# Attention row sums: from elementwise additions on VectorE to narrow TensorE matmuls with ones

### What does this kernel compute?

```python
Q, K, V = (heads(W_Q), heads(W_K), heads(W_V))          # B, 16 heads, S, 64
scores = jnp.einsum('bhqd,bhkd->bhqk', Q, K) / D_HEAD ** 0.5
scores = scores + causal                                  # -inf above the diagonal
probs = jax.nn.softmax(scores, axis=-1)
out = jnp.einsum('bhqk,bhkd->bhqd', probs, V)
```

### What was edited?

VectorE's running sum and fold are gone, and so is GpSimd's work: VectorE takes over the cast of the second half. TensorE multiplies the high and low parts with 32 columns of which all rows are ones: four narrow matmuls for each pair, each on its own strip of 32 columns of the array and so into its own 32 partitions of the sums' PSUM tile. They are issued for two pairs at a time. At the end of a block ScalarE copies the 128 partitions of partial sums to SBUF, and a float32 matmul with a matrix that picks rows 0, 32, 64 and 96 adds them. The split parts get six buffers instead of four, freed by the row sums, and the steps of a block's end are placed three to seven pairs after its last one.

```diff
+            e.memset(quarter[:, 0:32], 1.0)
+            e.memset(quarter[:, 32:128], 0.0)
...
-        ph = [T(f"ph{i}", [128, 1024], BF16) for i in range(4)]
-        pl = [T(f"pl{i}", [128, 1024], BF16) for i in range(4)]
-        psum = [T(f"sm{i}", [128, 1024]) for i in range(2)]
+        ph = [T(f"ph{i}", [128, 1024], BF16) for i in range(6)]
+        pl = [T(f"pl{i}", [128, 1024], BF16) for i in range(6)]
+        ssum = T("ssum", [128, 512])
...
+            def part_sums(n):
+                h, w, m = pairs[n]
+                g, c0 = h * 4 + w, first_col(w, m)
+                if m == 0 and g >= 2:
+                    e.wait_ge(a_lr, g - 1)
+                for i, (buf, j) in enumerate(((ph, 0), (ph, 1), (pl, 0), (pl, 1))):
+                    moving = buf[n % 6][:, j * 512 + c0:j * 512 + 512]
+                    if m == 0 and i == 0:
+                        ins = e.matmul(sum_ps(g)[:, c0:512], quarter[:], moving, start=True, stop=False,
+                                       skip_group_check=True)
+                    else:
+                        ins = e.matmul(sum_ps(g)[i * 32:i * 32 + 32, c0:512], quarter[:, 0:32], moving,
+                                       start=False, stop=(m == 4 * w + 3), tile_position=(0, i * 32),
+                                       skip_group_check=True)
+                return ins
+
             def row_sums(g):
                 e.wait_ge(a_ss, g + 1)
-                if g >= 2:
-                    e.wait_ge(a_lr, g - 1)
-                e.matmul(sum_ps(g), ones128[:, 0:64], psum[g % 2][:, 0:512], start=True, stop=True).then_inc(a_r, 1)
+                e.matmul(sum_ps(g)[0:64, :], first32[:, 0:64], ssum[:], start=True, stop=True).then_inc(a_r, 1)
...
-            for n, (h, w, m) in enumerate(pairs):
+            for n in range(len(pairs) + 6):
                 if n + 2 < len(pairs):
                     scores(n + 2)
-                if n >= 2:
+                if 0 <= n - 2 < len(pairs):
                     values(n - 2)
-                    hv, wv, mv = pairs[n - 2]
-                    if mv == 1 and hv * 4 + wv >= 1:
-                        row_sums(hv * 4 + wv - 1)
+                    if n % 2 == 1:
+                        part_sums(n - 3)
+                        part_sums(n - 2).then_inc(a_ps, 1)
+                if n - 5 in ended:
+                    row_sums(ended[n - 5])
...
             def high(n):
-                if n >= 4:
-                    e.wait_ge(a_o, n - 3)
+                if n >= 6:
+                    e.wait_ge(a_ps, (n - 6) // 2 + 1)
...
+            def sums(g):
+                e.wait_ge(a_ps, (last[(g // 4, g % 4)] + 1) // 2)
+                if g >= 1:
+                    e.wait_ge(a_r, g)
+                e.activation(out=ssum[:], in_=sum_ps(g), func=AF.Copy).then_inc(a_ss, 1)
...
         def dve(e):
             def parts(n):
-                if m == 0:
-                    e.tensor_copy(out=psum[g % 2][:], in_=p32[n % 3][:]).then_inc(a_s0, 1)
-                else:
-                    e.wait_ge(a_s0, n)
-                    e.tensor_add(out=cols(psum[g % 2], w, m), in0=cols(psum[g % 2], w, m),
-                                 in1=cols(p32[n % 3], w, m)).then_inc(a_s0, 1)
+                e.tensor_copy(out=ph[n % 6][:, 512 + c0:1024],
+                              in_=p32[n % 3][:, 512 + c0:1024]).then_inc(a_h1, 1)
...
-            def sums(g):
-                e.tensor_add(out=psum[g % 2][:, 0:512], in0=psum[g % 2][:, 0:512],
-                             in1=psum[g % 2][:, 512:1024]).then_inc(a_ss, 1)
...
-        def pool(e):
-                e.tensor_copy(out=ph[n % 4][:, 512 + c0:1024],
-                              in_=p32[n % 3][:, 512 + c0:1024]).then_inc(a_h1, 1)
```

More of the change, by code:

```diff
@@ L106, in build_program @@
     iota_p_c = const("iota_p_c", np.arange(128).reshape(128, 1))
+    first32_c = const("first32_c", np.broadcast_to((np.arange(128) % 32 == 0)[:, None], (128, 64)))
     tokno_c = const("tokno_c", np.arange(NT)[None, :] * 128 + np.arange(128)[:, None] + 1)
@@ L114, in build_program @@
     idb = A("idb", [128, 128], BF16)
+    first32 = A("first32", [128, 64], F32)
+    quarter = A("quarter", [128, 128], BF16)
     bg_sb = A("bg_sb", [128, D], F32)
@@ L141, in phase_consts @@
                   (ones128, ones_c), (before128, before_c), (iota_c, iota_c_c),
-                  (steps, steps_c), (iota_s, iota_s_c), (iota_p, iota_p_c), (tokno, tokno_c)]
+                  (steps, steps_c), (iota_s, iota_s_c), (iota_p, iota_p_c), (tokno, tokno_c), (first32, first32_c)]
         def sp(e):
@@ L972, in phase_attention @@
         a_s, a_p, a_h0, a_h1, a_pl = [sem("a_" + n) for n in ("s", "p", "h0", "h1", "pl")]
-        a_s0, a_o, a_ss = [sem("a_" + n) for n in ("s0", "o", "ss")]
+        a_o, a_ps, a_ss = sem("a_o"), sem("a_ps"), sem("a_ss")
         a_r, a_lr, a_rc, a_ol, a_os, a_at = [sem("a_" + n) for n in ("r", "lr", "rc", "ol", "os", "at")]
@@ L978, in phase_attention @@
         number = {u: n for n, u in enumerate(pairs)}
+        ended = {n: h * 4 + w for n, (h, w, m) in enumerate(pairs) if m == 4 * w + 3}
         last = {(h, w): number[(h, w, 4 * w + 3)] for h in range(H) for w in range(4)}
@@ L990, in sum_ps @@
         def sum_ps(g):
-            return PS[3][0:64, (g % 2) * 512:(g % 2) * 512 + 512]
+            return PS[3][:, (g % 2) * 512:(g % 2) * 512 + 512]
         def sp(e):
@@ L1045, in values @@
                     o = out_ps(g)[:, c0:512]
-                    e.matmul(o, v, ph[n % 4][:, j * 512 + c0:j * 512 + 512], start=(m == 0 and j == 0),
+                    e.matmul(o, v, ph[n % 6][:, j * 512 + c0:j * 512 + 512], start=(m == 0 and j == 0),
                              stop=False, skip_group_check=True)
-                    ins = e.matmul(o, v, pl[n % 4][:, j * 512 + c0:j * 512 + 512], start=False,
+                    ins = e.matmul(o, v, pl[n % 6][:, j * 512 + c0:j * 512 + 512], start=False,
@@ L1061, in pe @@
                 if n + 2 < len(pairs):
                     scores(n + 2)
-                if n >= 2:
+                if 0 <= n - 2 < len(pairs):
                     values(n - 2)
-                    hv, wv, mv = pairs[n - 2]
-                    if mv == 1 and hv * 4 + wv >= 1:
-                        row_sums(hv * 4 + wv - 1)
-            values(len(pairs) - 2)
-            values(len(pairs) - 1)
-            row_sums(H * 4 - 1)
+                    if n % 2 == 1:
+                        part_sums(n - 3)
+                        part_sums(n - 2).then_inc(a_ps, 1)
@@ L1077, in exps @@
                     e.wait_ge(a_pl, n - 2)
-                    e.wait_ge(a_s0, n - 2)
                     e.wait_ge(a_h0, n - 2)
@@ L1087, in high @@
                 e.wait_ge(a_p, n + 1)
-                if n >= 4:
-                    e.wait_ge(a_o, n - 3)
-                e.activation(out=ph[n % 4][:, c0:512], in_=p32[n % 3][:, c0:512],
+                if n >= 6:
+                    e.wait_ge(a_ps, (n - 6) // 2 + 1)
+                e.activation(out=ph[n % 6][:, c0:512], in_=p32[n % 3][:, c0:512],
                              func=AF.Copy).then_inc(a_h0, 1)
+            def sums(g):
[3 more added lines that the diff above has]
+                e.activation(out=ssum[:], in_=sum_ps(g), func=AF.Copy).then_inc(a_ss, 1)
             def finish(g):
@@ L1096, in finish @@
                     e.wait_ge(a_rc, g)
-                e.activation(out=lnr[:], in_=sum_ps(g), func=AF.Ln).then_inc(a_lr, 1)
+                e.activation(out=lnr[:], in_=sum_ps(g)[0:64, :], func=AF.Ln).then_inc(a_lr, 1)
                 e.wait_ge(a_o, last[(g // 4, g % 4)] + 1)
@@ L1107, in act @@
             exps(0)
-            for n, (h, w, m) in enumerate(pairs):
+            for n in range(len(pairs) + 7):
                 if n + 1 < len(pairs):
                     exps(n + 1)
[L1111 to L1114, removed]
+                if n < len(pairs):
+                    high(n)
+                if n - 3 in ended:
+                    sums(ended[n - 3])
+                if n - 6 in ended:
+                    finish(ended[n - 6])
         def dve(e):
@@ L1119, in parts @@
                 e.wait_ge(a_p, n + 1)
-                if n >= 4:
-                    e.wait_ge(a_o, n - 3)
-                g = h * 4 + w
-                if m == 0:
-                    if g >= 2:
-                        e.wait_ge(a_r, g - 1)
-                    e.tensor_copy(out=psum[g % 2][:], in_=p32[n % 3][:]).then_inc(a_s0, 1)
-                else:
-                    e.wait_ge(a_s0, n)
-                    e.tensor_add(out=cols(psum[g % 2], w, m), in0=cols(psum[g % 2], w, m),
-                                 in1=cols(p32[n % 3], w, m)).then_inc(a_s0, 1)
+                if n >= 6:
+                    e.wait_ge(a_ps, (n - 6) // 2 + 1)
+                c0 = first_col(w, m)
+                e.tensor_copy(out=ph[n % 6][:, 512 + c0:1024],
+                              in_=p32[n % 3][:, 512 + c0:1024]).then_inc(a_h1, 1)
```

(21 more changed lines are left out.)

### Where does the old version spend its time?

The page is one execution under the profiler, slowest core; times in us unless marked ns, Lnnn a source line. Parts: engine busy times, 40 slices in busy tenths (PEclk is TensorE's granted clock), DMA queues, the critical chain, the costliest instruction groups (busy, mean ns, idle before and its releaser), DMA issues.

```text
span 4441.5 us, 55837 instructions; the slowest of 8 cores (4398.4 to 4441.5 us)
## 1 busy us (share of the span) xinstructions
PE 3767.5 (85%) x16636; PEld 1786.7 (40%) x16636; DVE 2505.5 (56%) x2892; ACT 1495.8 (34%) x2137; POOL 1223.4 (28%) x1166
## 2 busy tenths in 40 slices
PE   7999889997899999987777777777777789798897
PEld 3444444443455555542323232223232234344443
DVE  3566633333522222218999999999999940144332
ACT  1233211111311111115666666666666620011111
POOL 0000035553000000004344444434444410000454
PEclk8899989998999999999999999999999999899898
DMA  4465545443422222112211111111111012210564
GB/s 156 143 188 173 167 126 161 145 151 114 160 72 67 67 67 72 58 57 90 54 29 29 30 29 29 29 30 42 45 29 29 1 38 77 107 34 27 180 205 124
DMA packets 117064, 381.17 MB, mean 86 GB/s; under 512 B 44576, under 2 KB 45216, under 8 KB 96288
## 3 DMA queue, kind: packets, MB, share of 16 engines
q0 software_dynamic: 80288, 217.21, 14.6%
q1 hardware_dynamic: 36480, 160.39, 12.7%
HBM read 485.43 MB, written 116.39 MB: 136 GB/s over the span
## 4 chain that ended last, share of the span: by engine, by line
PE 56%; DVE 17%; issue 12%; DMA 5%; ACT 5%; POOL 3%; DVEq 1%; ACTq 1%; POOLq 0%; SPq 0%; another core or an unknown queue 0%
PE ps L293 16%; DVE asm L1129 8%; DVE apl L1133 7%; PE ps L1201 5%; PE ps L339 4%; PE ps L341 4%; PE ps L340 4%; PE ps L758 4%; PE ps L759 4%; PE ps L757 4%; PE ps L740 2%; PE ps L742 2%; PE ps L741 2%; ACT aph L1090 2%; ACT ap L1081 2%
## 5 line engine op out<-in xcount | busy, mean ns | idle before, releaser
L1170 POOL CAST aph<-ap 128x512 bf16<-128x512 f32 (+3 forms) x640 | 714.8, 1120 | 892.7 <-ACT ap L1081 827.7
L1081 ACT ACTIVATE ap<-ps,sconst 128x1024 f32<-128x1024 f32 (+3 forms) x640 | 629.7, 984 | 568.1 <-DVE apl L1133 468.8
L1133 DVE TENSOR_TENSOR apl<-ap,aph 128x1024 bf16<-128x1024 f32 (+3 forms) x640 | 749.4, 1171 | 35.0 <-ACT aph L1090 20.4
L1129 DVE TENSOR_TENSOR asm<-asm,ap 128x1024 f32<-128x1024 f32 (+3 forms) x576 | 670.7, 1164 | 0.8
L1046 PE MATMUL ps<-aph,av 128*128 128x512 bf16 (+3 forms) x1280 | 438.3, 350 | 233.3 <-DVE apl L1133 226.8
L1026 PE MATMUL ps<-aqh,ak 128*128 128x512 bf16 (+3 forms) x1280 | 445.6, 351 | 209.5 <-ACT ap L1081 182.0
L293 PE MATMUL ps<-fawg,faxT 128*128 128x512 f32 x1024 | 473.1, 623 | 0.0
L1031 PE MATMUL ps<-aql,ak 128*128 128x512 bf16 (+3 forms) x1280 | 445.4, 351 | 0.0
L1048 PE MATMUL ps<-apl,av 128*128 128x512 bf16 (+3 forms) x1280 | 439.0, 351 | 0.0
L1090 ACT ACTIVATE aph<-ap 128x512 bf16<-128x512 f32 (+3 forms) x640 | 356.4, 557 | 0.0
L1026 PEld LDWEIGHTS ps<-aqh,ak 128*128 128x128 bf16 x1280 | 124.3, 97 | 485.7 <-issue 431.8
(11 more groups left out here) (223 smaller groups left out, 5626.7 us busy)
## 6 DMA issues: line engine op xcount, KB each, us to landing
fawe<-we_rows SPq DMA_DIRECT2D x32, 1024.0 KB, 8.6
we_d<-fawe POOLq DMA_DIRECT2D x32, 1024.0 KB, 12.2
faxt<-x_in SPq DMA_DIRECT2D x32, 512.0 KB, 12.0
bxt<-x_d SPq DMA_DIRECT2D x32, 512.0 KB, 3.8
v_d<-bvb POOLq DMA_DIRECT2D x8, 2048.0 KB, 8.6
av<-v_d SPq DMA_DIRECT2D x16, 1024.0 KB, 11.1
kh_d<-bstage POOLq DMA_DIRECT2D x8, 1024.0 KB, 5.3
kl_d<-bstage POOLq DMA_DIRECT2D x8, 1024.0 KB, 7.7
```

Source lines behind the costliest of these rows:

```text
L1081: e.activation(out=cols(p32[n % 3], w, m), in_=cols(PS[n % 2], w, m), func=AF.Exp, scale=0.125, bias=shift_ap).then_inc(a_p, 1)
L1129: e.tensor_add(out=cols(psum[g % 2], w, m), in0=cols(psum[g % 2], w, m), in1=cols(p32[n % 3], w, m)).then_inc(a_s0, 1)
L1133: e.tensor_sub(out=cols(pl[n % 4], w, m), in0=cols(p32[n % 3], w, m), in1=cols(ph[n % 4], w, m)).then_inc(a_pl, 1)
L1170: e.tensor_copy(out=ph[n % 4][:, 512 + c0:1024], in_=p32[n % 3][:, 512 + c0:1024]).then_inc(a_h1, 1)
```

### What were the times without the change?

| | us |
|---|---|
| time, three runs | 4427.87, 4847.8, 4907.54 |
| profiled execution: its time | 4443.04 |
| its span (slowest core; all cores 4398.4 to 4441.5) | 4441.5 |
| attention: first to last start of a value product (L1046) | 2012.2 to 3597.4 |
| busy over the span: PE, DVE, ACT, POOL | 3767.5, 2505.5, 1495.8, 1223.4 |
| granted TensorE clock, mean of each core | 0.959 to 0.968 |

### Did it help?

New time over old: 0.9406, so faster.

The time after the change is 0.9406 of the time before, 95% interval 0.9356 to 0.9455: faster by 5.9%. The kernel took 4153.53 and 4184.07 us, against 4427.87 us before. All times given here are of undisturbed runs, and since cores 4 to 7 were disturbed in the profiled execution of after, lines of its trace are those of core 0.

A forecast was written before the change was run, and what follows sets the result against it. VectorE was taken to bound the attention before, TensorE after: 1585 x 2.15 / 2.72 = 1253 us plus some 50 for waits, about 1300, a gain of 285, hence 4150 us in all, range 4060 to 4390.

The forecast's parts named there:

- 50 us for waits: In the attention: some 50 us added to 1253 us for waits between engines that now lie close together.
- VectorE is relieved and TensorE takes over: In the attention, per wide pair: VectorE falls from 2.72 to at most 1.68 us; TensorE sets the pace at about 2.15.
- half of a copy gave 350: GpSimd's 512-column cast, moved to VectorE: about 350 ns, estimated as half of the 1024-column copy (681 ns).
- the four narrow matmuls at 0.45 us a wide pair: On TensorE in the attention: four 32-column matmuls side by side, with weight loads and form switch, put at 0.45 us.
- the later block ends ... cost nothing on the path: At the attention's block ends: the later steps ride on buffers of six pairs and add no time.

### Why was the prediction right in its mechanism and wrong in three of its terms?

**The main cause.** The kernel became 5.9% faster (0.9406, 0.9356 to 0.9455) because the running sum left VectorE, the limit of the attention, and came to TensorE as narrow matmuls that run four at a time. The attention fell from 1585 to 1320 us. That the side-by-side run carries the gain was shown: with the four on one column strip, where they run one after another, the attention took 1633 us, longer than before the change, and the kernel 4479 us. What the six buffers for the split parts, instead of four, add was not tested by itself; that run had them too.

**The forecast.** It was 4150 us, from an attention of about 1300 us, 285 us less than before; the kernel took 4154 and 4184 us against 4428, and the attention took 1320 us, 265 less. So the direction, the place and nearly the size were met, but in part by luck. The sum scaled the whole 1585 us by the price of a wide pair after and before, 2.15 by 2.72 us, to 1253, and added 50 us for waits. At a mean width of 435 of 512 columns the pairs alone make 640 x 2.15 x 435 / 512 = 1169 of the 1253 us; so 84 us, which nobody named, and the 50 stood for everything beside the pairs. By the same working the pairs came out at 1115 us, 54 less, and the rest at 205, 71 more. The two errors nearly cancel.

**Right: VectorE is relieved and TensorE takes over.** VectorE was busy 288 of 300 us before the change and 212 after it, TensorE 221 and 286. The forecast was at most 1.68 us a wide pair on VectorE, 1.73 on ScalarE, and TensorE the slowest. Measured: 1.65, 1.74 and 2.05 us. The cast took 420 ns where half of a copy gave 350; the subtraction 1225 ns instead of 1332, with GpSimd idle. Neither sets the pace: with the cast back on GpSimd the attention took 1319 us, the same to 1 us.

**Wrong by size: the four narrow matmuls at 0.45 us a wide pair.** No row stood behind that price. They take 0.32: two rounds of 0.215 us for the eight of two pairs, and 0.2 us for going to the narrow form and back. The Trainium skill's page "TensorEngine Tiling (Array Packing)", under "Tiling Modes", says that different tiles work in parallel and that changing the tiling mode drains TensorE. The trace agrees with the first: four matmuls on separate strips start within 0.01 us of each other. It is in keeping with the second, and the runs price the trip: with the change of form made for every pair instead of every two, the attention grew by 62 us, 0.19 us for each of 320 more trips. What it is made of is not shown: at each change the first weight load, of 0.09 to 0.10 us, starts together with its matmul instead of one matmul ahead. The forecast pace was 2.15 us a pair; it is 2.05.

**Wrong: "the later block ends ... cost nothing on the path".** This is the step that failed. It looked at the six buffers of the split parts; the output has two, which alternate between blocks, and the first value product of a block waits until VectorE has added up the output two blocks earlier. The change puts that addition seven pairs after the block's last, where it was four before. Where the block between has only four pairs, once a head from the second head on, this comes too late: 15 waits. The timeline of TensorE in core 0 after the change (start us, duration us, instruction, idle time before and its releaser):

```profile
2499.69 0.38 PE L1037 MATMUL ps<-aql,ak 128*128 128x512 bf16 x1
2503.38 0.59 PE L1052 MATMUL ps<-aph,av 128*128 128x512 bf16 x1 [3.31 <-DVE aosum L1163]
2503.76 0.63 PE L1054 MATMUL ps<-apl,av 128*128 128x512 bf16 x1
2504.18 0.63 PE L1052 MATMUL ps<-aph,av 128*128 128x512 bf16 x1
```

TensorE stands still for 3.3 us. Behind the pause starts lie 0.38 and 0.42 us apart, not 0.215. The windows of that stretch (the columns: length, busy PE, PEld, DVE, ACT, POOL, clock, DMA share, GB/s) show why, the granted clock:

```profile
2499.69:2500.69 1.00, 0.38 (x3) 0.05 (x1) 0.02 (x1) 1.00 (x2) 0.00 (x0) 1.00 1.04 229
2500.69:2503.38 2.69, 0.00 (x0) 0.03 (x1) 1.82 (x2) 2.56 (x5) 0.00 (x0) 1.00 1.02 303
2503.38:2505.04 1.66, 1.66 (x5) 0.56 (x5) 1.50 (x3) 0.00 (x0) 0.00 (x0) 0.50 0.53 212
2505.04:2506.53 1.49, 1.49 (x7) 0.82 (x6) 1.18 (x2) 0.00 (x0) 0.00 (x0) 0.50 0.04 11
2506.53:2508.38 1.85, 1.85 (x14) 0.57 (x12) 0.00 (x0) 1.38 (x2) 0.00 (x0) 0.93 0.00 0
```

0.50 is 1.2 GHz, half of 2.4; before the pause it was 1.00. The 15 waits add up to 50.2 us, and 14 of them have such a stretch behind them: in all, 59 us of TensorE's work in core 0 ran at 0.50, which lost about 30 us. With ScalarE's copy and this addition moved to three and four pairs after the block's last, and nothing else changed, the waits and the half clock were gone and the attention took 1237.5 us: 82 us less, 50 of waiting and 32 as the difference, near the 30 read directly. The kernel then took 4090 us.

**Missing in the sum: the matmul that closes a block.** It is in float32 and was there before the change, when TensorE had time to spare (221 of 300 us busy). With TensorE as the limit it counts: the slot behind the last value product ended at 2466.15, the next score product started at 2467.25 us.

```profile
2465.94 0.38 PE L1054 MATMUL ps<-apl,av 128*128 128x512 bf16 x1
2466.24 1.07 PE L1077 MATMUL ps<-assum,first 128*64 128x512 f32 x2
2467.25 0.39 PE L1032 MATMUL ps<-aqh,ak 128*128 128x512 bf16 x1
```

That is 1.1 us for each of 64 blocks, 70 us, which the forecast did not name. No run took this matmul away; that it costs its full time follows from the sum below, and from TensorE being busy 300 of 300 us once the waits were gone.

**The account of TensorE after the change**, worked out from these rows. A pair has 435 of 512 columns in the mean (24 of 40 have 512, the other 16 have 320 in the mean), so a full matmul costs 0.2155 x 435 / 512 = 0.183 us.

| TensorE in the attention | us |
|---|---|
| 5120 products of scores and values x 0.183 | 937 |
| 512 mask matmuls x 0.06 | 31 |
| 640 pairs x (0.183 narrow + 0.108 change of form) | 186 |
| 64 first matmuls of a block, full width, x 0.215 | 14 |
| 64 closing matmuls x 1.1 | 70 |
| 15 waits for the output buffer | 50 |
| half clock behind them, 59 us of work at 0.50 | 30 |
| sum (measured 1320) | 1318 |

The last two terms, 80 us, are what an earlier addition gave back: 82 us were measured, and the terms above them add up to 1238 us, where 1237.5 were measured.

### What carries over to other kernels?

When work moves from the limiting engine to one with idle time, recount everything that this engine does once it is the limit: work that hid in its idle time, as the closing matmuls here, costs its full time. A step that is put off to smooth a stream must still come before the shortest round through the buffers it frees; here a four-pair block decided, not the long ones. Narrow matmuls on separate column strips are worth grouping, as long as the changes between narrow and full form stay few.

### What did the runs show of the hardware?

- Four matmuls of 128 rows and 32 columns on separate strips start within 0.01 us of each other and cost one round of 0.215 us; on one strip four cost 0.86 us.
- Going to the narrow form and back costs 0.2 us (0.19 from the attention's 62 us, 0.215 from the timeline). At either change the weight load of 0.09 to 0.10 us does not run ahead of its matmul, as it does between full matmuls.
- Of 15 pauses of 3.3 to 3.6 us in an otherwise unbroken stream, 14 were followed by work at a granted clock of 0.50, 59 us of it in all; the pauses cost 82 us, of which only 50 were waiting.
- GpSimd's cast of 128x512 took 698 ns beside a VectorE busy 181 of 300 us, and 1199 ns beside that of the kernel before, busy 288 of 300 us.
